# Edge walks of a graph layer: the ring's gathers wait for vector's merge instead of PE's sum

## The edit

In both walks gpsimd's wait before it gathers into a used ring slot is put on another semaphore. `summed` is raised by PE's last matmul of a sum, `merged` by vector's addition of that sum to ACC. `merged` is raised once before the walk, hence the + 1.

```diff
@@ walk, gpsimd
             def fetch(n, r, before=None):
                 if before is not None:
-                    pool.wait_ge(summed, sums_after(before))
+                    pool.wait_ge(merged, sums_after(before) + 1)
                 for b in range(B):
                     pool.indirect_dma_start(G[:, r, b, :], None, table, IndexOn(ap=SRC[:, n * B + b:n * B + b + 1], axis=0)).then_inc(fetched[r], 16)
```

## What the kernel has to compute

```python
h = (x @ W).reshape(n, heads, out_ch)
e = leaky_relu(a_src[src] + a_dst[dst], 0.2)
p = exp(e - m[dst])
denom = segment_sum(p, dst)
out = segment_sum(h[src] * (p / denom[dst])[..., None], dst)
```

## Where the time went without the edit

| | before |
|---|---|
| median time, 3 runs | 3089.2 us (3088.85 to 3089.49) |
| profiled execution, its span (no other time of it is recorded) | 3496.7 us |
| PE / PE loads busy | 2565.5 / 1946.0 us |
| vector / scalar busy | 2351.0 / 1216.7 us |
| gpsimd busy | 1853.8 us |
| gathers, walk 1 and walk 2 (880 each) | 857.7 and 843.1 us busy |
| DMA traffic | 525.63 MB |
| mean granted TensorE clock | 0.850 |

### Its profile

The page is one execution under the profiler, slowest core; times in us unless marked ns, Lnnn a source line. Parts: engine busy times, 40 slices in busy tenths (PEclk is TensorE's granted clock), DMA queues, the critical chain, the costliest instruction groups (busy, mean ns, idle before and its releaser), DMA issues. The chain is left out here.

```text
span 3496.7 us, 46884 instructions
## 1 busy us (share of the span) xinstructions
PE 2565.5 (73%) x11245; PEld 1946.0 (56%) x11245; DVE 2351.0 (67%) x7101; ACT 1216.7 (35%) x4548; POOL 1853.8 (53%) x1990
## 2 busy tenths in 40 slices
PE   8677776777777777793676666566666667599998
PEld 6555555555555555682555554445544446476766
DVE  6688887888888788874565545556766667354535
ACT  5344554554444344341222110122322202333342
POOL 2466666666666666205666666666666663311111
PEclk9899999888889999896777777777777776699999
DMA  6577777777777677314555664543443443412120
GB/s 197 180 215 206 218 220 219 209 221 217 211 211 204 203 204 201 102 56 127 149 153 150 169 160 127 172 112 105 115 111 110 112 115 104 137 49 86 53 90 13
DMA packets 237917, 525.63 MB, mean 150 GB/s; under 512 B 50033, under 2 KB 116828, under 8 KB 237667
## 3 DMA queue, kind: packets, MB, share of 16 engines
q0 software_dynamic: 118128, 361.70, 36.5%
q1 hardware_dynamic: 105014, 147.69, 13.9%
q10 hardware_dynamic: 14524, 13.40, 1.1%
HBM read 476.98 MB, written 49.57 MB: 151 GB/s over the span
## 5 line engine op out<-in xcount | busy, mean ns | idle before, releaser
L1319 POOL DMA_INDIRECT weights<-table,SRC x880 | 843.1, 958 | 605.9 <-issue 235.9
L826 POOL DMA_INDIRECT w_G<-table,SRC x880 | 857.7, 975 | 465.2 <-issue 237.8
L926 PE MATMUL PS<-w_G,w_S 128*128 128x260 f32 x3520 | 940.2, 423 | 114.2 <-DVE ACC L1002 79.9
L926 PEld LDWEIGHTS PS<-w_G,w_S 128*128 128x128 f32 x3520 | 711.1, 209 | 256.0 <-issue 121.1
L1498 PE MATMUL PS<-weights 128*128 128x257 f32 x1760 | 601.6, 491 | 51.4 <-issue 25.4
L1693 DVE TENSOR_TENSOR ACC<-ACC,PS 128x257 f32 x464 | 196.3, 423 | 465.0 <-remote 284.8
L1498 PEld LDWEIGHTS PS<-weights 128*128 128x128 f32 x1760 | 404.4, 248 | 138.1 <-issue 54.7
L995 DVE TENSOR_TENSOR w_G<-w_G,PS 128x512 f32<-128x512 f32 x660 | 432.8, 682 | 39.7 <-issue 15.7
L859 ACT ACTIVATE w_G<-w_G 128x64 f32<-128x64 f32 x1760 | 443.3, 334 | 19.6 <-ACT w_G L848 11.9
L1002 DVE TENSOR_TENSOR ACC<-ACC,PS 128x520 f32 x464 | 320.1, 690 | 163.0 <-remote 90.3
L1338 ACT ACTIVATE w_PW<-w_Z 128x4 f32<-128x4 f32 x220 | 45.2, 205 | 932.3 <-DVE w_Z L1678 702.0
(11 more groups left out here) (325 smaller groups left out, 3448.0 us busy)
## 6 DMA issues: line engine op xcount, KB each, us to landing
w_DR<-rows SPq DMA_DIRECT2D x146, 384.0 KB
weights<-in_L_ffn_w SPq DMA_DIRECT2D x16, 1024.0 KB, 7.9
w_G<-table,SRC POOLq DMA_INDIRECT x880
weights<-table,SRC POOLq DMA_INDIRECT x880
table<-ROW SPq DMA_DIRECT2D x49, 260.0 KB, 2.1
w_OWN<-table SPq DMA_DIRECT2D x49, 260.0 KB
xbuf<-XR SPq DMA_DIRECT2D x8, 1040.0 KB
XR<-xbuf SPq DMA_DIRECT2D x7, 1040.0 KB, 5.4
```

The costliest lines, as they stand in the source:

```text
L826: pool.indirect_dma_start(G[:, r, b, :], None, table, IndexOn(ap=SRC[:, n * B + b:n * B + b + 1], axis=0)).then_inc(fetched[r], 16)
L926: last = pe.matmul(PS[:, 2 * at + a, 0:W // layer.banks], lhsT, rhs, start=b == slots[0], stop=b == slots[-1])
L1319: pool.indirect_dma_start(G[:, r, b, :], None, table, IndexOn(ap=SRC[:, n * B + b:n * B + b + 1], axis=0)).then_inc(fetched[r], 16)
```

## Measured

Run time stayed within half a per cent, up by 0.23%.

| | before | after |
|---|---|---|
| median, 12 runs each | 3088.3 us (3084.8 to 3090.3) | 3094.3 us (3092.0 to 3096.9) |
| ratio of after to before | | 1.0023, 95% interval 1.0015 to 1.0030 |
| span of the profiled execution | 3496.7 us | 3090.3 us |
| mean granted TensorE clock in it | 0.850 | 0.901 |

What follows compares the result with a forecast made beforehand. The prediction took vector and gpsimd together to bound both walks, with no instruction added or removed. It added 2 us for delays that show to 3089.2, giving about 3091 us, with a range of 3082 to 3108.

Steps and rivals of the forecast that it cites:

- both walks bounded by vector and gpsimd: Both walks: vector and gpsimd bound them together, gpsimd at 5.0 us per batch of four gathers, 1,100 us per walk.
- The delay of one release: Gpsimd's wait before reusing a slot: released after the merge near 930.70 instead of at 929.02, 1.7 us later.
- a possible gain: Gathers drifting off vector's or the loads' bursts, an indirect gain no row shows; faster by over 0.2% got 0.14.
- At most one delay in each walk: On the path that sets the end, at most one delay per walk shows: 0 to 3.4 us, taken as 2.
- A lead of 12.8 us: End of walk 1: last gather at 1436.8, its logits at 1449.6; taking off 1.7 leaves about 11 us for landing.
- Vector idled only 1.9 us: Walk 2: vector's idle time at the reduction behind the gather wait was only 1.9 us.
- The landing: Arrival of gathered rows, which the trace doesn't time; about 11 us of lead was taken to be left for it.
- The closed loop: Ring of six: landing eats the lead, 1.7 us enters once per turn, 61 us in walk 1, 3150 us; slower had 0.30.
- The likeliest case: Whole kernel: time within 0.2% of before, at 3091 us, chance 0.56.

Runs made afterwards that it cites:

- the old wait: Walk 1 as profiled in the kernel with the new wait in walk 2 alone, walk 1 as before: 3089.6 us, ratio 0.9995 to the kernel before.

## Review

### Why the prediction was right on the range and wrong on a term

**Main cause.** In walk 1, gpsimd gathers batch n+6 into the slot of batch n. The change starts a held gather later. From batch 144 on gpsimd, at 5.0 us per batch, is slower than vector and never makes up for what the hold there cost it; vector works off the gathers' lead and waits for rows from about batch 170 on. Put into walk 1 alone the new wait took 3097.8 us against 3091.6 before; into walk 2 alone 3089.6, no difference. For the slots of batches 131 on alone in walk 1 it cost 6.5 us, with the first gather of batch 144 starting 3.7 us later in the walk (745.5 us after the first gather of the walk, against 741.8). In the changed kernel it is 5.2 us (747.0), and walk 1's gathers last 1130.2 us instead of 1125.9. So 4.3 of the 6.0 us are seen in one pair of traces, and 5.1 and 3.3 with the new wait in walk 1 alone and in its late part alone. The rest is smaller than what single executions differ by, the timed runs of the kernel before spanning 5.5 us, and is not located. With the new wait for the slots up to batch 130 alone the kernel took 2.8 us more (0.3 to 5.9), of which the trace shows 1.2; so a smaller share comes from the earlier holds.

**No instruction added, both walks bounded by vector and gpsimd at about 5 us per batch: right, but in turn and not together.** In a run of normal length vector bounds most of walk 1: after the change it waits 2.7 us for rows up to 1000 us of the span, and 14.3 us in the rest of the walk, where gpsimd is the bound. In walk 2 it waits 192 us for them.

**The delay of one release is 1.7 us: the step that failed.** It was read at an ordinary batch with two sums. Batches 136 to 138 have four sums, and the last of them is merged behind an own-row addition and two scalings; there the gather started at 875.22 instead of 870.51, 4.7 us. About 4.0 of it is the release; the rest is that vector was later itself. One of its instructions in each batch, the turned one-hot (L963), took 0.55 us there instead of 0.34, and 59.8 instead of 58.1 us in total up to batch 144. So the gathers' place in time costs a little too, which the prediction named only as a possible gain. With the new wait for the slots from batch 131 on alone vector was not later, and the gather still was, by 3.7 us. That release is the one that decides, because slow batches are where vector falls behind and holds gpsimd, and behind it there are only holds of 0.2 us, too small to absorb it.

**At most one delay in each walk shows, 2 us in all: right in kind for walk 1, mis-sized, wrong for walk 2.** What counts is indeed not the number of holds. The forecast was 2 us, and 6.0 came (4.6 to 9.3). The new wait held gpsimd 13.8 us in 26 places against 5.1 in 5, but the gathers lost only 4.3 us. Most of an early delay goes into the next hold: with the new wait for the slots up to batch 130 alone, gathers 2.7 us late at batch 140 were 0.4 late at 144. In walk 2 none of the delay shows, as the merge is always done when gpsimd asks: the gaps there are the usual 0.30 us, and with the new wait in walk 2 alone the kernel took 3089.6 us against 3091.6.

**A lead of 12.8 us at the end of walk 1, of which 11 remain for the landing: right sum, wrong run.** This was read, from the last gather to its logits, in a profiled execution 13% longer than the timed ones. In runs of normal length the same distance is 4.1 us with the old wait and 4.5 with the new, and landing takes a median of 3.9 us after the issue: no lead is left. Counted from the first of a batch's four gathers it is 7.9 and 8.2 us, against 3.75 + 3.9 = 7.7. The lead from the first gather is used up from batch 144 (19.9 us with the old wait, 16.3 with the new) to about 170, as vector needs less than gpsimd's 5.0 us per batch there (with the old wait the lead is 11.4 us at batch 170 and 9.1 at 181). Where a lead decays to nothing before the end, what a hold takes from it is paid in full.

**"Vector idled only 1.9 us" in walk 2: the row says so, but it was the wrong row.** In that long profile vector was idle elsewhere, before its merges:

```profile
DVE ACC L1693 <- remote: 284.8, 82, 7.7
...
DVE ACC L1693 <- PE PS L1498: 128.0, 69, 9.6
```

The granted clock of TensorE was about 0.76 in its walk 2, and 0.80 to 0.86 in the run of normal length, where vector waits 192 us for gathered rows instead. What "remote" stands for is not known.

**The landing, which the prediction left untimed: 3.9 us.** The Trainium skill says (Perfetto Trace Analysis, DMA Instruction — SWDGE (GPSIMD)) that the profiled end of such a DMA is the end of descriptor generation and not of the data movement; this agrees with the 0.95 us shown and the 3.9 us to landing. The Trainium skill (DMA: Bandwidth & Descriptors, Anatomy of one DMA — SWDGE (gpsimd) path) fits 2.0 us + bytes / 436e3, which is an estimate of 2.6 us for a gather's 266,240 bytes; the trace has 3.9, with the DMA engines about 81% busy in walk 1, and the measurement decides.

**The closed loop as strongest rival, 3150 us: right mechanism, far too large.** The 1.7 us don't come in at every turn of the ring. A wait moved a whole batch further, some 5 us, in walk 1, cost 21.5 us (3113.1 against 3091.6), and even that isn't once per turn of the ring: 214 / 6 x 5 would be about 180.

**The likeliest case** was given as no change within 0.2%, at 3091 us. The time is 3094.3, inside 3082 to 3108, and 0.23% slower (0.15 to 0.30), at the border. The range held because it was 26 us wide and not because the size was right; with 4 us for the deciding release instead of 1.7, slower would have deserved more than 0.30.

### What to carry to other kernels

A prefetching engine with a lead in a ring pays little for a later release as long as a later hold takes it up; it pays in full for the last hold after which it is the slower one. So find where the lead falls to its floor (issue plus landing), go back to the last hold, and measure the delay at that batch rather than at a typical one. And compare the profiled span with the timed runs before reading waits from it: lead and waits for data in a stalled profile can hide that an engine bounds a walk.

### What the runs showed of the hardware that was not expected

The gap before an instruction can name a releaser even when nothing was waited for. Gpsimd's 42 gaps behind vector's merge in walk 2 sum to 12.8 us and are 0.30 us each, just like those marked issue.

One vector instruction takes longer or not by where it begins against a gather. In walk 1 after the change L963 (128 x 512, bf16) took 0.54 us on average in the 47 cases where it began about 0.5 us after the start of a gather, and 0.34 where it began about 0.2 or 0.9 us after one. The 220 of them took 86.9 us after and 84.7 with the old wait. The cause is open.

Gpsimd's gathers themselves got slightly shorter while it was held more. 849.6 us busy in walk 1 after, 853.6 with the old wait; in batches 100 to 139 the walk advanced by 204.0 us either way, although the changed kernel has a hold of 0.2 us every three batches there and the other none. Why is open.
